# Summing a layer's forward and backward recurrences in PSUM with identity products, half of the channels at a time

## The edit

The two adds of fwd, bwd and U on VectorE are replaced by three products with the identity on TensorE (`recurrence_sums`), which accumulate fwd, bwd and U in a PSUM bank, one bank for each half c of the channels. VectorE's scans signal after each half. The ratio is formed half by half, reading PSUM. In VectorE's list `hidden_low(b - 1)` now stands between the scans and the ratio of batch b (before: `hidden_low(b - 2)` behind the ratio); in ScalarE's list `hidden_high(b - 1)` stands ahead of `squares(b)`; in TensorE's list `hidden_transposes(b - 1)` stands between the sums of the two halves, and filler products (`keep_clock`) are added.

```diff
@@ TensorE
+            def recurrence_sums(b, c):
+                E2, U2, fwd, bwd, rat = cond_buf[0]
+                pe.wait_ge(s["scans_done"], 2 * b + c + 1)
+                pe.wait_ge(s["u_ready"], b + 1)
+                if b >= 1:
+                    pe.wait_ge(s["ratT_ready" if c else "sum_read"], b)
+                for k, part in enumerate((fwd, bwd, U2[:, b % 2])):
+                    last = nc.tensor.matmul(pb[c].rearrange("p (k n) -> p k n", k=2), ident, part[:, :, c * S:(c + 1) * S],
+                                            start=k == 0, stop=k == 2)
+                last.then_inc(s["u_used" if c else "sum_done"], 1)
+
+            pe.wait_ge(s["zeros_ready"], 2)
+            pe.wait_ge(s["fT_copied"], B)
             for b in range(B):
+                recurrence_sums(b, 0)
+                if b >= 1:
+                    hidden_transposes(b - 1)
+                keep_clock(pw[:, :], 4)
+                recurrence_sums(b, 1)
+                keep_clock(pw[:, :], 4)
                 ratio_transposes(b)
-                hidden_transposes(b)
+                keep_clock(pw[:, :], 4)
+            hidden_transposes(B - 1)
@@ ScalarE
             for b in range(B):
-                squares(b)
                 if b >= 1:
                     hidden_high(b - 1)
+                squares(b)
                 normalise_rows(b)
                 if b + 2 < B:
                     exponentials_of_batch(b + 2, b % 2, cond_buf[0])
                 if b == 1:
                     split_high()
@@ VectorE
-            def mixing_ratio(b):
-                dve.wait_ge(s["e_ready"], b + 1)
-                link(scans(E2[:, b % 2], fwd, bwd, lambda c: decay[:, 0, c, b:b + 1]))
-                link(V.tensor_tensor(fwd[:, :, :], fwd[:, :, :], bwd[:, :, :], ALU.add))
-                dve.wait_ge(s["u_ready"], b + 1)
-                V.tensor_tensor(fwd[:, :, :], fwd[:, :, :], U2[:, b % 2], ALU.add).then_inc(s["u_used"], 1)
-                dve.wait_ge(s["u_used"], b + 1)
-                link(V.tensor_scalar(fwd[:, 1, :], fwd[:, 1, :], 1e-8, None, ALU.max))
-                link(V.reciprocal(bwd[:, 1, :], fwd[:, 1, :]))
-                if b >= 1:
-                    dve.wait_ge(s["rat_done"], b)
-                V.scalar_tensor_tensor(rat, fwd[:, 0, :], tf[:, 5, b:b + 1], bwd[:, 1, :], ALU.mult, ALU.mult)\
-                    .then_inc(s["ratT_ready"], 1)
+            def scans(b, c):
...
+                last.then_inc(s["scans_done"], 1)
+
+            def mixing_ratio(b, c):
+                E2, U2, fwd, bwd, rat = cond_buf[0]
+                columns = slice(c * S, (c + 1) * S)
+                dve.wait_ge(s["u_used" if c else "sum_done"], b + 1)
+                link(V.tensor_scalar(fwd[:, 1, columns], pb[c][:, S:2 * S], 1e-8, None, ALU.max))
+                link(V.reciprocal(bwd[:, 1, columns], fwd[:, 1, columns]))
+                V.scalar_tensor_tensor(rat[:, columns], pb[c][:, 0:S], tf[:, 5, b:b + 1], bwd[:, 1, columns], ALU.mult, ALU.mult)\
+                    .then_inc(s["ratT_ready" if c else "sum_read"], 1)
...
             for b in range(B):
-                mixing_ratio(b)
+                for c in range(C):
+                    scans(b, c)
+                if b >= 1:
+                    hidden_low(b - 1)
+                for c in range(C):
+                    mixing_ratio(b, c)
                 if b + 2 < B:
                     clamp_keys(b + 2)
-                if b >= 2:
-                    hidden_low(b - 2)
                 first_input(b)
-            hidden_low(B - 2)
```

More of the change, by code:

```diff
@@ L239, in build @@
             "act_link dve_link pool_link dve_paused "
-            "fT_done fT_copied kmin_ready ek_ready e_ready tfsum tf_exp dec_exp sg_exp ku_ready uexp_ready u_ready u_used "
+            "scans_done sum_done sum_read fT_done fT_copied kmin_ready ek_ready e_ready tfsum tf_exp dec_exp sg_exp ku_ready uexp_ready u_ready u_used "
             "ratT_ready rat_done x0_ready ssq_ready rstd_ready xn_ready hTp_done hi_done hlo_done "
@@ L1138, in _ @@
             clamp_keys(1)
[L1140 to L1150, removed]
@@ L1152, in mixing_ratio @@
-            def mixing_ratio(b):
-                E2, U2, fwd, bwd, rat = cond_buf[0]
-                dve.wait_ge(s["e_ready"], b + 1)
-                link(scans(E2[:, b % 2], fwd, bwd, lambda c: decay[:, 0, c, b:b + 1]))
-                link(V.tensor_tensor(fwd[:, :, :], fwd[:, :, :], bwd[:, :, :], ALU.add))
-                dve.wait_ge(s["u_ready"], b + 1)
-                V.tensor_tensor(fwd[:, :, :], fwd[:, :, :], U2[:, b % 2], ALU.add).then_inc(s["u_used"], 1)
-                dve.wait_ge(s["u_used"], b + 1)
-                link(V.tensor_scalar(fwd[:, 1, :], fwd[:, 1, :], 1e-8, None, ALU.max))
-                link(V.reciprocal(bwd[:, 1, :], fwd[:, 1, :]))
-                if b >= 1:
-                    dve.wait_ge(s["rat_done"], b)
-                V.scalar_tensor_tensor(rat, fwd[:, 0, :], tf[:, 5, b:b + 1], bwd[:, 1, :], ALU.mult, ALU.mult)\
-                    .then_inc(s["ratT_ready"], 1)
+            def scans(b, c):
+                E2, U2, fwd, bwd, rat = cond_buf[0]
+                if c == 0:
+                    dve.wait_ge(s["e_ready"], b + 1)
+                a = decay[:, 0, c, b:b + 1].to_broadcast([P, S])
+                for k in range(2):
+                    src = E2[:, b % 2, k, c * S:(c + 1) * S]
+                    V.tensor_tensor_scan(out=fwd[:, k, c * S:(c + 1) * S], data0=a, data1=src, initial=0.0,
+                                         op0=ALU.mult, op1=ALU.add)
+                    last = V.tensor_tensor_scan(out=bwd[:, k, c * S:(c + 1) * S][:, ::-1], data0=a, data1=src[:, ::-1],
+                                                initial=0.0, op0=ALU.mult, op1=ALU.add)
+                last.then_inc(s["scans_done"], 1)
```

## What the kernel has to compute

```python
ek  = exp(min(kf, 30));  ekv = ek * vf
# forward scan: nf, df;   backward scan: nb, db    (a = a * decay + ekv, b = b * decay + ek)
euk = exp(min(u + kf, 30))
num = nf + nb - ekv + euk * vf
den = df + db - ek + euk
out = sigmoid(r) * (num / max(den, 1e-8)) * (0.8 + 0.2 * tf)
...
h = rmsnorm(out, ln_w)          # first step of the attention behind it
```

## The kernel as it stood

| what | value |
|---|---|
| time, median of 3 runs (lowest to highest) | 667.56 us (666.88 to 669.56) |
| profiled execution: its time, its span | 666.96 us, 665.2 us |
| TensorE's granted clock, mean of the span; 0 to 112 us | 0.944; 1.00 |
| busy in 14.8 to 78.2 us (63.4 us): DVE, ACT, POOL, PE | 60.75, 21.26, 28.70, 7.80 us |
| x0 of batches 0, 1, 2, 3 ends at | 33.1, 49.3, 64.4, 78.2 us |
| eight scans of batch 3 | 64.27 to 69.03 us |
| clamp (L1161), last product (L1165) of a ratio, 128x512 | 0.43 us, 0.75 us |
| from the end of L1165 of batch 3 to the end of its x0 product | 76.18 to 78.15 us |
| hidden_high (L836), hidden_low (L1180), a batch | 0.82 us, 0.87 us |
| first projection starts | 86.6 us |

### Profiler output for the unedited kernel

How to read it: one execution, slowest core, us unless ns; L and a number is a source line. 1 busy time by engine, 2 the same in 40 slices (tenths; PEclk the granted TensorE clock), 3 DMA queues, 4 the chain that set the end, 5 groups by cost and what they waited for, 6 DMA issues and landing times.

```text
span 665.2 us, 9463 instructions
## 1 busy us (share of the span) xinstructions
PE 519.6 (78%) x3103; PEld 350.4 (53%) x3103; DVE 512.1 (77%) x973; ACT 357.7 (54%) x760; POOL 258.7 (39%) x212
## 2 busy tenths in 40 slices
PE   2011298699999999997499979999989998447775
PEld 1000133478888788886145646556556665223453
DVE  4999877788888888874539769878798788339893
ACT  3226235687777778773053545635635555236671
POOL 3465014744444455414460783533270600440011
PEclk9999999999999999998589989999999999578797
DMA  8200003040000000003911842360534110120000
GB/s 263 113 0 0 0 1 126 21 147 1 1 1 1 1 1 25 9 1 95 319 46 41 298 86 45 128 145 25 182 91 167 33 25 16 58 78 0 9 25 32
DMA packets 28363, 44.24 MB, mean 67 GB/s; under 512 B 4795, under 2 KB 21435, under 8 KB 28059
## 3 DMA queue, kind: packets, MB, share of 16 engines
q1 hardware_dynamic: 20843, 31.43, 14.3%
q0 software_dynamic: 3072, 8.14, 5.5%
q10 hardware_dynamic: 4400, 4.06, 1.8%
HBM read 38.51 MB, written 5.12 MB: 66 GB/s over the span
## 4 chain that ended last, share of the span: by engine, by line
PE 50%; DVE 28%; issue 7%; ACT 6%; POOL 3%; DMA 2%; another core or an unknown queue 1%; DVEq 0%; SPq 0%; ACTq 0%; POOLq 0%; PEldq 0%
PE pw L422 9%; PE pb L422 8%; PE pb L611 8%; PE sc L463 5%; PE sc L611 5%; PE po L422 4%; PE pt L474 3%; DVE areg L1162 2%; DVE areg L1148 2%; DVE areg L1146 2%; PE pt L620 1%; POOL breg L1737 1%; DVE areg L1509 1%; DVE areg L1159 1%
## 5 line engine op out<-in xcount | busy, mean ns | idle before, releaser
L611 PE MATMUL pb<-wreg,areg 128*128 x184 | 84.9, 605 | 0.8 <-ACT areg L962 0.8
L1709 POOL TENSOR_TENSOR breg<-breg,con 128x512 f32<-128x512 f32 x32 | 40.7, 1273 | 81.0 <-ACT breg L861 81.0
L422 PE MATMUL pw<-areg 128*128 128x256 f16 x406 | 59.1, 281 | 10.1 <-DVE areg L1517 10.1
L611 PE MATMUL sc<-wreg,areg 128*128 x184 | 63.2, 486 | 0.0
L422 PE MATMUL pb<-areg,wreg 128*128 128x512 f16 x240 | 58.7, 381 | 2.1 <-ACT breg L861 1.9
L869 ACT ACTIVATE breg<-breg,mx 128x128 f32<-128x128 f32 (+1 forms) x128 | 56.6, 445 | 2.0 <-DVE mx L1270 2.0
L463 PE MATMUL sc<-areg,breg 128*128 128x128 f32 (+1 forms) x256 | 48.2, 332 | 6.4 <-DVE mx L1270 5.2
L611 PEld LDWEIGHTS pb<-wreg,areg 128*128 128x128 f32 x184 | 34.1, 195 | 35.9 <-issue 35.3
L422 PEld LDWEIGHTS pw<-areg 128*128 128x128 f16 x406 | 40.3, 101 | 20.6 <-DVE areg L1517 13.8
L1704 POOL TENSOR_TENSOR breg<-breg 128x512 f32<-128x512 f32 x32 | 44.5, 1390 | 4.5
L463 PEld LDWEIGHTS sc<-areg,breg 128*128 128x128 f32 x256 | 38.5, 193 | 13.8 <-issue 4.2
(11 more groups left out here) (249 smaller groups left out, 1311.0 us busy)
## 6 DMA issues: line engine op xcount, KB each, us to landing
wreg<-in_L_ffn_w SPq DMA_DIRECT2D x24, 896.0 KB, 13.0
ys_dram<-areg ACTq DMA_DIRECT2D x23, 128.0 KB
wreg<-in_L_ffn_wq SPq DMA_DIRECT2D x1, 2048.0 KB, 9.4
wreg<-in_L_ffn_wo SPq DMA_DIRECT2D x1, 2048.0 KB, 8.2
areg<-in_fside_BxSxS ACTq DMA_DIRECT2D x4, 256.0 KB, 5.1
x_in<-in_x SPq DMA_DIRECT2D x4, 256.0 KB, 3.9
h_dram<-areg SPq DMA_DIRECT2D x8, 128.0 KB
out_dram<-areg SPq DMA_DIRECT2D x8, 128.0 KB, 1.7
```

The costliest lines, as they stand in the source:

```text
L422: last = nc.tensor.matmul(bank, w(a), m(b), start=first and k == 0, stop=final and k == 2)
L611: last = nc.tensor.matmul(bank, xsT[:, parity, c * P:(c + 1) * P], wreg[:, bass.ds(base + (m * C + c) * FF + lo, w)], start=c == 0, stop=c ...
L1709: G.tensor_tensor(t2[:, parity, :].rearrange("p (b n) -> p b n", b=2), t2[:, parity, :].rearrange("p (b n) -> p b n", b=2), rope_sin.rearr ...
```

## On the chip

Change in run time: +1.8%.

The changed kernel takes 679.68 us (median of 8 runs, 677.70 to 680.97) against 667.80 us (8 runs, 664.82 to 669.56): the ratio is 1.0178, 95% interval 1.0158 to 1.0198, or 11.9 us more. The profiled execution took 682.25 us (span 680.4 us); it is the slowest of the changed kernel's executions, so its stages may show somewhat more than the median does.

A forecast was written before the change was run, and what follows sets the result against it. VectorE was taken to set the pace during the first layer's recurrences. Batches 0 to 3 summed as -4.9 + 3.3 + 8.1 + 0.4 = +6.9 us, so 667.6 + 6.9 = 674.5 us, range 670.5 to 677.5.

The forecast's parts named there:

- a new wait of VectorE: First layer's recurrences: ratio of batch b waits for hidden_high(b-1) on ScalarE; batch 1 +3.3 us, batch 2 +8.1 us.
- the failed step: TensorE in the recurrences: clock full and engine mostly idle, so the identity products hardly show; no separate size given.
- Batches 1 and 2: Times between x0 products: batch 1 19.5 us against 16.2, batch 2 23.2 us against 15.1.
- its steps behind the conversion: Batch 2 after split_high: hidden_high 0.8, hidden_low 0.9, half ratios about 4.9, transposes and x0 1.9; used as 8.6 us.
- Removing the adds: VectorE in the recurrences: two full-width adds go, 5.9 + 8.2 us over four batches; the reciprocal stays.
- the case without the wait: Recurrence stage with nothing else moved: removing the adds would save about 12 us.
- These two terms: Batch 0 4.9 us less, its adds being gone; batch 3 waits only for transposes, 14.3 us against 13.9.
- The strongest way to the other side: hidden_high's results come before the scans end, VectorE never stops: about 12 us gained, 655.5 us; faster by over 0.5%: chance 0.06.
- Carried to the end: Behind x0 of batch 3 the chain stays and nothing waits for a clock time, so the +6.9 us shift reaches the end.

## Afterwards

### Why the prediction was right in direction and too small in size

The prediction was 674.5 us, 6.9 us more than before, with a range up to 677.5; measured were 679.7 us, 11.9 us more. The direction and its cause were right; one step failed, and it carries the miss.

**Main cause of the measured loss, and it was forecast: a new wait of VectorE.** The change puts hidden_low of the batch before between the scans and the ratio on VectorE. It needs hidden_high, which in ScalarE's list stands behind the second exponential of a later batch and, once, behind the 6 us conversion of the projection weights. In the changed kernel VectorE stands still for 20.4 us before hidden_low: 6.4 us in batch 1, 9.5 in batch 2 and 4.4 in batch 3, of which 2.5 belong to the failed step below. The new places on VectorE and ScalarE alone, put into the kernel before without any sum on TensorE, cost 18.9 us (685.97 against 667.06). With hidden_low alone put back to its old place on VectorE, the changed kernel took 661.77 us, 17.9 us less; in its profiled execution batches 1 and 2 gained 11.7 us of that (30.85 against 42.56), and batch 3 and the stretch behind it, where the first sum and 12 filler products now ran at TensorE's high level, gained 5.4 us. With VectorE's list left as changed and hidden_high moved ahead of the second exponential on ScalarE, it took 666.71 us, 13.0 us less. There batches 1 and 2 gained 13.4 us; their first sums were 3.9 us shorter in all (2.84 us each against 4.46 and 5.10), so an estimate from these durations leaves about 9.5 us for the list. Either side of the wait undoes it, so it is the pair that costs.

The Trainium skill, "TensorE: Matmul & The Clock Gate", section "Architectural detail: the array is 16× 32×32, not 1× 128×128", says that the queues of ScalarE and VectorE work strictly in the order of their instructions. The trace agrees: hidden_high's data were there at 59.0 us, and it ran at 65.46 us, behind the conversion.

**Batches 1 and 2 came out as forecast, in part because two misses offset each other.** Forecast were 19.5 and 23.2 us from one x0 product (VectorE's last step of a batch) to the next; measured were 19.20 and 23.36, against 16.15 and 15.08 before. In batch 1 the second exponential ended 10.3 us behind x0 of batch 0, where the forecast had 11; the two half ratios took 5.4 us (43.73 to 49.09 us), where it had 4.9. Two of the forecast's figures are off by 0.1 us, and cancel: its steps behind the conversion add up to 8.5, where it used 8.6 for batch 2, and batch 3 of the kernel before took 13.80 us, where it used 13.9.

**Removing the adds was placed rightly on VectorE's path, and its worth was put too high.** Forecast were about 12 us for the case without the wait. With the wait taken away by putting hidden_low back, the kernel took 661.77 us, 5.3 us under the kernel before, and only 2.0 us of that were there at the end of x0 of batch 3; another 2.0 us came behind it, where 12 filler products took 2.75 us instead of 4.68. The ratio waits 10.1 us in all for the sums, each of which can start only behind the scans of its half, and in halves it takes 5.4 us where the whole took 4.6 (71.58 to 76.18 us in batch 3 before).

**The step that failed: "TensorE's granted clock is full here and it idles most of the time, so the identity products hardly show".** The sums do show, because TensorE was at its low level when they came. The granted clock of 1.00 that the prediction read did not tell the pace: four transposes took 1.11 us there, against 0.60 us at the high level. The first sum of batch 0 took 5.45 us behind 9.2 us of idle time, the second 2.74 us behind dense work. So batch 0 ended 1.3 us earlier instead of 4.9; its two adds had taken 5.4 us, and the forecast set next to nothing against them for the sums. In batch 3 the first sum took 5.36 us at a granted clock of 0.51, held up the transposes and hidden_high behind it, and the batch took 16.78 us instead of the 14.3 forecast. These two terms miss by 3.6 + 2.5 = 6.1 us in the profiled execution; the medians miss by 5.2. With more filler products, so that all sums ran at the high level, the changed kernel took 673.95 us. Batch 0 ended 2.4 us earlier, batch 3 took 14.25 us, and batches 1 and 2, at 18.72 and 22.95 us, kept their waits of 6.4 and 9.6 us. That time is close to the 674.5 us forecast, and partly by luck: even at the high level VectorE waited 1.2 us for the sums of batch 0, and that batch ended 1.3 us later than forecast; batch 1 made up 0.8 us of it.

The Trainium skill, "TensorE: Matmul & The Clock Gate", section "What's actually happening", says that the default state is the throttled one and that activity lifts it. The trace agrees: 5.45 us behind idle time, 2.74 us behind work, for the same six instructions.

**The strongest way to the other side**, that hidden_high comes before the scans end, did not happen in any batch of the changed kernel: hidden_high ended 11.0, 15.2 and 9.1 us after x0 of the batch before (42.91, 66.27 and 83.51 against 31.86, 51.06 and 74.42), and the eight scans of those batches ended 4.7, 5.7 and 4.7 us after it. The prediction saw no order of ScalarE's list that would allow it; with hidden_high ahead of the second exponential it comes close, as VectorE's wait in batch 2 was 0.87 us there.

**Carried to the end: held.** The first projection started 13.4 us later (99.98 against 86.57), and the profiled executions differ by 15.3 us (682.25 against 666.96); nothing behind gave the shift back. What makes the further 1.9 us of that pair stays open; the medians differ by 11.9.

### What to carry to other kernels

When an instruction that needs another engine's result moves up in an in-order list, read the other engine's list up to that result: here the gain from taking 14.1 us of adds off VectorE was lost to waits of 6.4 and 9.5 us that two moved lines made. Work moved to an idle TensorE is to be priced at its low clock, here twice the duration (5.45 us against 2.74), unless the engine is kept busy up to it. The gap right ahead does not tell the level by itself: a first sum behind a gap of 1.49 us took 5.36 us in the changed kernel, and one behind 2.33 us took 2.84 us with hidden_low put back. A change that does two things is worth timing in halves: here all of it but VectorE's new order was worth -5.3 us, the new places on VectorE and ScalarE without the sums +18.9, and the whole change +11.9.

### What the runs showed of the hardware

The granted clock in the profile's rows does not always tell the pace. In the kernel before it reads 1.00 from 0 to 112 us, yet the four transposes of a ratio took 1.11 us there (timeline of the kernel before):

```profile
31.21 1.11 PE L399 MATMUL sc<-con,areg 128*128 128x128 f32 x4 [21.59 <-DVE areg L1165]
```

In the changed kernel four transposes of the same form took 0.60 us behind dense work (82.03 us, granted clock 1.00) and 1.11 us at a granted clock of 0.50 (72.51 us). So the kernel before ran them at the low level under a reading of 1.00, and so did the changed kernel with the first sum of batch 0 at 18.6 us. In the changed kernel the reading first falls between 30.5 and 30.8 us, in the kernel before between 128 and 132 us. Up to there the durations of equal instructions tell the level, and the reading does not. The Trainium skill, "TensorE: Matmul & The Clock Gate", section "Seeing it yourself", says that recorded clock events have been observed to be unreliable on trn2, and wants them cross-checked. These rows agree.
